# A two-layer graph network on one core: the order of the first loads, and the pace of the sort inside the table stage

## The edit

The first block of x is loaded by itself, before everything else, and its statistics are a group of their own; the groups of seven become one of 1, one of 6 and six of 7. The edge lists are loaded after two loads of weights, the rest of the weights after the small arrays. Only one more group of x follows before the loop over blocks; each later one is issued behind a block's table stores. VectorE works on x before it prepares the edges. The turns of the sort, before two a block in the first three blocks of a sort and one in the others (two: after products 2 and 7; one: after product 3), are one a block after product 7, but for the second sort's first block, which has two. So the first sort's turns stand in blocks 5 to 25 (before 5 to 22), the second's in 28 to 47 (before 25 to 42), and the second sort's opening levels in 26 to 28 (before 23 to 25).

```diff
-        self.first = [(3, 6), (23, 26)]
-        self.segments = 27
+        self.first = [(3, 6), (26, 29)]
+        self.segments = 30
-        for s, b in enumerate((5, 25)):
-            left = self.TURNS
-            while left:
-                n = min(left, 2 if left > self.TURNS - 6 else 1)
-                self.turns_at[s][b] = n
-                left -= n
-                b += 1
+        for s, (b, twice) in enumerate(((5, 0), (28, 1))):
+            for i in range(self.TURNS - twice):
+                self.turns_at[s][b + i] = 2 if i < twice else 1
...
+    FIRST = [0, 1] + list(range(CH, NB + 1, CH))
+    NX = len(FIRST) - 1
...
     # SyncE
+            load_x(0)
+            load_w(0)
+            load_x(1)
+            load_w(1)
             for j, a in enumerate((dst, src, typ)):
                 sp.dma_start(raw[0:EP, j, :], a.rearrange("(p w) -> p w", w=EW)).then_inc(loaded, 16)
-            load_x(0)
-            for g in range(GR):
-                # load of weights g; behind g == 1: wl, w1x, bias_rows, att_rows
...
-            for c in range(1, NCH):
-                load_x(c)
+            # wl, w1x, bias_rows, att_rows
+            for g in range(2, GR):
+                load_w(g)
+            load_x(2)
...
                 table_rows(0, b)
+                if b % CH == 0 and b // CH + 3 < NX:
+                    load_x(b // CH + 3)
...
     # ScalarE, and TensorE in the same way with turn()
-                    if g == 3 and len(turns) == 1:
-                        take_turn(*turns[0])
-                    if g == 7 and len(turns) == 2:
-                        take_turn(*turns[1])
+                    if g == 7 and turns:
+                        take_turn(*turns[-1])
...
     # VectorE
-            dve.wait_ge(loaded, 48)
-            # blocks(0), blocks(1), compose(0), constants
-            statistics(0)
-            inverse_deviation(0)
-            normalised_x(0)
+            for c in range(2):
+                statistics(c)
+                inverse_deviation(c)
+                normalised_x(c)
+            # memsets
+            dve.wait_ge(loaded, 48)
+            # constants, blocks(0), blocks(1), compose(0)
```

More of the change, by code:

```diff
@@ L65, in __init__ @@
         self.hist = [(0, 3), (6, 13)]
-        self.first = [(3, 6), (23, 26)]
-        self.segments = 27
+        self.first = [(3, 6), (26, 29)]
+        self.segments = 30
         self.turns_at = [[0] * nb for _ in range(2)]
-        for s, b in enumerate((5, 25)):
-            left = self.TURNS
-            while left:
-                n = min(left, 2 if left > self.TURNS - 6 else 1)
-                self.turns_at[s][b] = n
-                left -= n
-                b += 1
-            assert b <= nb
+        for s, (b, twice) in enumerate(((5, 0), (28, 1))):
+            for i in range(self.TURNS - twice):
+                self.turns_at[s][b + i] = 2 if i < twice else 1
         steps = [7 * 8 // 2]
@@ L277, in build @@
         dv = sem("dv")
-        x_in = [sem(f"x_in{c}") for c in range(NCH)]
+        x_in = [sem(f"x_in{c}") for c in range(NX)]
         w_in = [sem(f"w_in{g}") for g in range(GR)]
@@ L384, in _, with load_x, load_w @@
         def _(sp):
+            def load_x(c):
+                b0, b1_ = FIRST[c], FIRST[c + 1]
+                if c == NX - 1:
+                    b1_ -= 1
+                sp.dma_start(x_all[:, b0:b1_, :], x[b0 * P:b1_ * P, :].rearrange("(b p) d -> p b d", p=P)).then_inc(x_in[c], 16)
+            def load_w(g):
+                sp.dma_start(wrel[:, 2 * g:2 * g + 2, :, :], wf[2 * g:2 * g + 2, :, :].rearrange("r (c i) o -> i r c o", i=P)).then_inc(w_in[g], 16)
+            load_x(0)
+            load_w(0)
@@ L407, in _ @@
-            for c in range(1, NCH):
-                load_x(c)
-            sp.wait_ge(x_tail_zero, 1)
-            sp.dma_start(x_all[0:N - full_rows, NB - 1, :], x[full_rows:N, :]).then_inc(x_in[NCH - 1], 16)
+            sp.dma_start(wl[:, :, :], wloop.rearrange("(c i) o -> i c o", i=P)).then_inc(w_all, 16)
+            for c in range(2):
+                sp.dma_start(w1x[:, c, 0:DH].rearrange("p (h f) -> p h f", f=F1)[:, :, 0:F_HEAD],
+                             w1[c * P:(c + 1) * P, :].rearrange("i (h f) -> i h f", h=H)).then_inc(w_all, 16)
@@ L412, in table_rows @@
+            for j, b in enumerate((bself, bf, bb, b1)):
+                sp.dma_start(bias_rows[:, j, :], b.partition_broadcast(P)).then_inc(w_all, 16)
+            for j, b in enumerate((att_src, att_dst)):
+                sp.dma_start(att_rows[:, j, :], b.rearrange("h f -> (h f)").partition_broadcast(P)).then_inc(w_all, 16)
+            for g in range(2, GR):
+                load_w(g)
+            load_x(2)
             def table_rows(s, it):
@@ L421, in _ @@
                 table_rows(0, b)
+                if b % CH == 0 and b // CH + 3 < NX:
+                    load_x(b // CH + 3)
+                if b % CH == 0 and b // CH + 3 == NX - 1:
+                    sp.wait_ge(x_tail_zero, 1)
+                    sp.dma_start(x_all[0:N - full_rows, NB - 1, :], x[full_rows:N, :]).then_inc(x_in[NX - 1], 16)
                 if b == plan.segments:
@@ L573, in deviations @@
                 act.wait_ge(var_ready, c + 1)
-                nc.scalar.activation(rstd[:, c * CH:(c + 1) * CH], mv[:, c * CH:(c + 1) * CH, 1], ACT.Sqrt, bias=eps[:, 0:1]).then_inc(std_ready, 1)
+                nc.scalar.activation(rstd[:, FIRST[c]:FIRST[c + 1]], mv[:, FIRST[c]:FIRST[c + 1], 1], ACT.Sqrt, bias=eps[:, 0:1]).then_inc(std_ready, 1)
             def features(b):
@@ L609, in take_segments @@
                 nc.scalar.copy(loc_out[0:n, c % 2, :], bank[2][0:n, P:2 * P]).then_inc(loc_copied, 1)
+            deviations(0)
             act.wait_ge(consts, NCONST)
-            deviations(0)
             features(0)
+            deviations(1)
             h0, h1 = plan.hist[1]
@@ L631, in _ @@
                         take_segments(b - plan.segments - 1)
-                    if g == 4 and b % CH == 3 and b // CH + 1 < NCH:
-                        deviations(b // CH + 1)
+                    if g == 4 and b % CH == 3 and b // CH + 2 < NX:
+                        deviations(b // CH + 2)
             act.sem_inc(hT_again, 1)
@@ L682, in _ @@
             for c in range(NCH):
-                act.wait_ge(var_ready, NCH + c + 1)
+                act.wait_ge(var_ready, NX + c + 1)
                 nc.scalar.activation(rstd[:, c * CH:(c + 1) * CH], mv[:, c * CH:(c + 1) * CH, 1], ACT.Sqrt, bias=eps[:, 0:1]).then_inc(std_ready, 1)
@@ L814, in _ @@
                         turn(*turns[0])
[L815 to L818, removed]
+                    if g == 7 and turns:
+                        turn(*turns[-1])
                     if g == 5 and 0 < b - plan.segments <= NSEG:
@@ L973, in _ @@
             link = Link(dve, dv)
[L974 to L977, removed]
-            dve.wait_ge(loaded, 48)
+            link(V.memset(eps[:, :], EPS))
             def compose(s):
@@ L992, in blocks @@
                 dve.wait_ge(blk_ready, s + 1)
[L994 to L1003, removed]
-            def statistics(c):
[L1006 to L1011, removed]
+            def statistics(c):
+                dve.wait_ge(x_in[c], 32 if c == NX - 1 else 16)
+                b0, n = FIRST[c], FIRST[c + 1] - FIRST[c]
+                for u in range(n):
+                    link(V.bn_stats(stats[:, u, :], x_all[:, b0 + u, :]), wait=u == n - 1)
+                for u in range(n):
+                    link(V.bn_aggr(mvs[:, u, :], stats[:, u, :]), wait=u == n - 1)
+                V.tensor_copy(mv[:, b0:b0 + n, :], mvs[:, 0:n, :]).then_inc(var_ready, 1)
                 dve.wait_ge(var_ready, c + 1)
@@ L1015, in inverse_deviation @@
                 dve.wait_ge(std_ready, c + 1)
-                link(V.reciprocal(rstd[:, c * CH:(c + 1) * CH], rstd[:, c * CH:(c + 1) * CH]))
+                v = rstd[:, FIRST[c]:FIRST[c + 1]]
+                link(V.reciprocal(v, v))
             def normalised_x(b):
@@ L1161, in attention_columns @@
                         link(V.tensor_reduce(to, prod, AX.X, ALU.add))
-            statistics(0)
-            inverse_deviation(0)
-            normalised_x(0)
+            for c in range(2):
+                statistics(c)
+                inverse_deviation(c)
+                normalised_x(c)
+            link(V.memset(keys[0], INFKEY))
+            for s in range(2):
+                link(V.memset(sidx[s][:, T:T + 16], 0), wait=False)
+            dve.wait_ge(loaded, 48)
+            dve.wait_ge(consts, NCONST)
+            link(V.tensor_scalar(thresholds[:, :], thresholds[:, :], 0.5, None, ALU.add), wait=False)
+            link(V.tensor_scalar(pad_key[:, :], pad_key[:, :], 24, (1 << 24) - 1, ALU.logical_shift_left, ALU.bitwise_or), wait=False)
+            link(V.tensor_scalar(iota_p[:, :], iota_p[:, :], 1, None, ALU.bitwise_and))
+            link(V.tensor_scalar(minus_p[:, :], iota_pf[:, :], -1.0, None, ALU.mult), wait=False)
```

(14 more changed lines are left out.)

## What the kernel has to compute

```python
h = maximum(layernorm(x), 0)
# layer 0: one 256x256 projection of every node for each of 16 edge types
proj = einsum('ni,rio->rno', h, Wf)               # the table, forward
m_forward  = segment_sum((proj[etypes, src] + bias_f) / degree(dst), dst)
# backward the same with Wb, and src and dst exchanged
x = x + 2 * (h @ loop_weight) + self_bias + m_forward + m_backward
# layer 1: attention with 8 heads over the same edges
h1 = maximum(layernorm(x), 0) @ W
x = x + softmax_over_incoming_edges(a_src[src] + a_dst[dst]) * h1[src] + bias
```

## Where the time went without the edit

| what | value |
|---|---|
| time, median of 3 runs | 4410.46 us (4404.22 to 4415.27) |
| the profiled execution: time, span | 4414.3 us, 4412.5 us |
| TensorE, matmul busy | 3639.8 us (82% of the span) |
| VectorE busy | 2419.1 us (55%) |
| ScalarE busy | 1651.0 us (37%) |
| GpSimd busy | 2640.4 us (60%) |
| L776, products of the forward table | 706.5 us, 1568 matmuls, 28.0 to 884.0 us |
| L785, turns of the sort | 336 transposes, 138.6 to 788.6 us |

### One profiled run, no edit

The page is one execution under the profiler, slowest core; times in us unless marked ns, Lnnn a source line. Parts: engine busy times, 40 slices in busy tenths (PEclk is TensorE's granted clock), DMA queues, the critical chain, the costliest instruction groups (busy, mean ns, idle before and its releaser), DMA issues.

```text
span 4412.5 us, 48423 instructions
## 1 busy us (share of the span) xinstructions
PE 3639.8 (82%) x11150; PEld 2056.1 (47%) x11150; DVE 2419.1 (55%) x5369; ACT 1651.0 (37%) x3479; POOL 2640.4 (60%) x2650
## 2 busy tenths in 40 slices
PE   5899899989999999987989888885667766677773
PEld 2444444445555555543333333332445555555552
DVE  7667767234444444444333333334567777777777
ACT  1463333312222222223333333332345555555552
POOL 1000000077777777777777777777777777777773
PEclk9999999999999999986565666555777788878876
DMA  6233233366666666664333333334344444444445
GB/s 195 108 142 142 106 139 133 147 218 206 205 205 205 205 205 203 204 163 107 105 105 105 105 105 105 105 105 61 113 120 125 126 126 127 129 127 129 128 124 101
DMA packets 244697, 618.93 MB, mean 140 GB/s; under 512 B 55094, under 2 KB 107466, under 8 KB 244547
## 3 DMA queue, kind: packets, MB, share of 16 engines
q0 software_dynamic: 119808, 330.72, 28.6%
q1 hardware_dynamic: 124738, 286.52, 18.0%
HBM read 388.98 MB, written 228.06 MB: 140 GB/s over the span
## 4 chain that ended last, share of the span: by engine, by line
PE 45%; POOL 23%; issue 11%; DVE 11%; DMA 7%; SPq 1%; ACT 1%; DVEq 0%; ACTq 0%; POOLq 0%
PE bank L829 16%; POOL arena L525 14%; PE bank L776 10%; PE bank L838 10%; PE bank L922 5%; POOL arena L556 3%; POOL wreg L556 3%; DMA arena<-table,sidx 3%; POOL xr L556 2%; DVE arena L1052 2%; DVE arena L1053 2%; DVE arena L1378 2%; PE bank L883 1%; DMA arena<-gtab,sidx 1%; DMA wreg<-gtab,sidx 1%
## 5 line engine op out<-in xcount | busy, mean ns | idle before, releaser
L525 POOL DMA_INDIRECT arena<-table,sidx x1664 | 1614.9, 970 | 1403.8 <-DMA table<-wreg 875.3
L838 PE MATMUL bank<-arena 128*128 128x257 f32 x3328 | 1339.3, 519 | 191.3 <-DMA arena<-table,sidx 116.3
L838 PEld LDWEIGHTS bank<-arena 128*128 128x128 f32 x3328 | 703.9, 239 | 929.0 <-issue 439.1
L829 PE MATMUL bank<-wreg,hT 128*128 128x512 f32 x1568 | 742.3, 596 | 9.8 <-ACT hT L639 9.8
L776 PE MATMUL bank<-wreg,hT 128*128 128x512 f32 x1568 | 706.5, 604 | 19.0 <-ACT wreg L586 18.6
L1244 DVE TENSOR_TENSOR arena<-arena,bank 128x257 f32 x832 | 352.0, 423 | 640.2 <-PE bank L838 578.8
L1244 DVE TENSOR_TENSOR wreg<-wreg,bank 128x257 f32 x832 | 351.9, 423 | 627.4 <-PE bank L838 556.5
L645 ACT COPY wreg<-bank 128x512 f32<-128x512 f32 x392 | 229.8, 586 | 793.2 <-PE bank L829 793.2
L776 PEld LDWEIGHTS bank<-wreg,hT 128*128 128x128 f32 x1568 | 300.6, 195 | 359.3 <-issue 355.1
L1378 DVE TENSOR_TENSOR arena<-arena,bank 128x264 f32 x832 | 355.5, 427 | 199.8 <-PE bank L922 184.6
L586 ACT COPY wreg<-bank 128x512 f32<-128x512 f32 x392 | 229.7, 586 | 468.5 <-PE bank L776 444.3
(11 more groups left out here) (195 smaller groups left out, 3353.2 us busy)
## 6 DMA issues: line engine op xcount, KB each, us to landing
table<-wreg SPq DMA_DIRECT2D x392, 512.0 KB, 3.1
arena<-table,sidx POOLq DMA_INDIRECT x1664, 2.8
wreg<-locd SPq DMA_DIRECT2D x52, 512.0 KB, 4.1
hTd<-hT SPq DMA_DIRECT2D x49, 128.0 KB, 2.6
xin<-hTd SPq DMA_DIRECT2D x49, 128.0 KB, 3.0
xr<-in_x SPq DMA_DIRECT2D x6, 896.0 KB, 11.1
wreg<-segd SPq DMA_DIRECT2D x52, 96.5 KB
arena<-gtab,sidx POOLq DMA_INDIRECT x288, 2.8
```

The source lines that it names most:

```text
L525: pool.indirect_dma_start(rows[:, t % 16, 0:D], None, table[s], bass.IndirectOffsetOnAxis(sidx[s][:, t:t + 1], 0)).then_inc(gathered[t % 1 ...
L829: mm = nc.tensor.matmul(bank[g % 2][:, :], hT[:, 0, c, :], wrel[:, 2 * g:2 * g + 2, c, :], start=(c == 0), stop=(c == 1))
L838: nc.tensor.matmul(bank[4 + u % 4][:, 0:DA], oh[:, u, :], rows[:, u, 0:DA], start=True, stop=True).then_inc(agg_done, 1)
```

## Expected

TensorE was taken to set the table stage's pace, with later stages following in series. Start 15 plus turns 63, less 24 coming back and 2 for loads, gives 52 us: 4358 us, between 4338 and 4388.

## Measured

Run time went down by 1.2%.

The changed kernel takes 4354.61 us (median; 4353.58 to 4361.18) against 4412.57 us of the kernel before on the same chip: a ratio of 0.9875, 95% interval 0.9858 to 0.9892, or 58 us less. The forecast was 4358 us.

A forecast was written before the change was run, and what follows sets the result against it.

The forecast's parts named there:

- TensorE sets the pace, and a gap closed in the table stage shortens the whole: Table stage: TensorE works nearly without a gap except program-order waits, and later stages follow in series; no size of its own.
- The turns: Table stage: TensorE's 43.5 us of waits for VectorE's sort pieces plus 20 us of slow restart; nearly all 63 us go.
- slow restarts: Table stage: TensorE comes out of each longer wait at a lower clock, put at 20 us over the stage.
- The part that comes back: Between the two sorts: VectorE needs 55 us, TensorE's work covers 35; some 20 us of waiting and 4 of restart stay.
- A whole block of time for each piece, so that nearly all the waits go: Sort turns in the table stage: with 15 us for each piece, nearly all of the 63 us should go.
- The start: Before the first table store: one load of x remains ahead of it, about 12 of 14.29 us issuing go; 15 us gained.
- The earlier first product gains nothing by itself: Kernel start: TensorE beginning earlier brings no gain, since the first table store is still behind all weights.
- 2 us for loads of x among the stores: Table stage's blocks: loads of x issued among the table stores may cost 2 us.
- The way to a slower kernel: Five later x loads each hold table stores back 18.6 us: 93 lost against 54 won, about 4450 us; chance of slower 0.03.

## Afterwards

### Why the prediction was right, and where its terms were off

**The outcome.** The kernel became 58 us faster (4412.6 to 4354.6 us; 4358 had been forecast). The larger part is that TensorE no longer waits for VectorE's sort inside the table stage: the new places of the sort's turns alone, on the kernel before, ended the stage at 836.3 us in place of 884.5 and gave 4365.0 us, 48 of the 58 us. The rest is the start: the new order of loads alone ended the stage at 875.2 us and gave 4404.8 us. The two parts add up, 48.2 + 9.4 of 58.3 us in the trace.

**TensorE sets the pace, and a gap closed in the table stage shortens the whole: right from the stage to the whole, only in part inside it.** The stage ended 58.3 us earlier and the span was 59.8 us shorter. Inside the stage the gap at the start was not gained in full (below).

**The turns, forecast as 39 us net (63 of waiting and slow restarts, less 24 that come back between the sorts): the mechanism was right, the size too small; 48 us.** TensorE's waits at the turns fell from 43.5 us to 6.8 us. The part that comes back was mis-sized. The VectorE chain from the last turn of one sort to the first of the next is 55.1 us before (429.85 to 484.92 us) and 55.2 us after (443.81 to 498.98 us), as forecast. Of these, 35 us of TensorE's work at full clock leave 20 us; but these 20 us are waiting and slow restarts together, and the forecast added another 4 us for the restarts. Measured are 9.06 + 6.83 = 15.9 us of waiting, and the matmuls around it at a mean granted clock of 0.89. And before there were 2.9 us of waits for normalised rows in the same place, which the forecast had not counted among what goes. The slow restarts it had put at 20 us, less 4 that return, and that came out: with the new turns alone the stage gained 48.2 us, of which 30.9 us are waits (43.5 + 2.9 before, 9.0 + 6.5 after; the forecast has 43.5 less 20) and 0.8 us lie ahead of the sum of the edge counts, so 16.5 us are matmuls that ran faster. Before, in the three blocks with two turns (140 to 209 us), the mean granted clock was 0.90, between its levels of 1.2 and 2.4 GHz; with the new turns alone TensorE is busy for all of the same 69 us at 1.00, and in the changed kernel it is busy without a gap from 131 to 445 us at 1.00.

**A whole block of time for each piece, so that nearly all the waits go: most of the reason, not all of it.** With the new loads in all three kernels, the stage ended at 875.2 us with the old places of the turns, at 839.8 us with one turn a block after the block's third product (4368.9 us in all), and at 826.2 us with the turn after the eighth. So one a block, with the later second sort that comes with it, is worth 35.3 us, and the place in the block 13.6. The forecast had read the waits as mostly those of two turns in one block, and 30 of the 43.5 us do stand in such blocks. But 14.4 of these are at the first turn of a sort, which waits for the end of the sort's opening, and 8.5 us stand in or just behind the blocks with segments. With one turn a block after the third product 13.8 us at the openings were still there. Behind the last product, the end of the first sort's opening, the counts and the segments fall into TensorE's work instead of in front of a turn.

**The start, forecast as 15 us: the cause was right, and the step from an earlier store to an earlier stage failed; 10 us.** The queue of loads ahead of the first table store is what held the first blocks: with all loads of x put ahead of that store again, and the first product as early as in the changed kernel, TensorE's stall behind it came back (16.8 us in place of 4.3) and the stage ended 7.2 us later. With the new turns in both kernels, the new start let TensorE go on behind that store 15.9 us earlier (59.60 to 43.69 us), as forecast. But it brought the sum of the edge counts forward by 13.2 us (94.81 to 81.65 us), the first turn only by 9.8 (139.49 to 129.72 us) and the end of the stage by 10.1. TensorE in the changed kernel, at the sum of the counts, the products behind it and the first turn:

```profile
81.65 0.66 PE L792 MATMUL bank<-count,ones 125*128 125x49 f32 x2 [3.27 <-DVEq L1182]
82.11 6.32 PE L778 MATMUL bank<-wreg,hT 128*128 128x512 f32 x8
...
129.72 1.04 PE L787 MATMUL bank<-ident,arena 128*128 128x128 f32 x8
```

What took the difference is VectorE: it counts the edges of all blocks from 25.68 to 81.53 us, and began that only 1.4 us earlier than before (27.05). In the kernel before this was done at 86.86 us, 8.7 us ahead of TensorE's sum; now TensorE waits 3.3 us for it and runs the sum and its next eight matmuls in 0.66 and 6.32 us; with the old start they took 0.32 and 3.66 us, 3.0 us less. The forecast had looked at TensorE and the queue, and not at the engine that would become the later one when they were faster. With a long GpSimd memset moved out of the way, the count began 1.30 us earlier, and the first turn came 1.29 us earlier.

**"The earlier first product gains nothing by itself": right.** In the kernel with that memset moved, TensorE's first product began 10.3 us earlier still (6.11 in place of 16.37 us), and the stage ended only 1.9 us earlier.

**2 us for loads of x among the stores: nothing was seen.** ScalarE waits three times for a store, 9.8 us in all, but TensorE only once behind it, 4.3 us, and that is behind the first store.

**The way to a slower kernel, later loads holding back the stores by 18.6 us each: it did not occur.** From 131 to 445 us, in which three of the five later loads are issued, TensorE is busy for every microsecond. The sum of 52 us came close to 58 partly by luck: a start too large by 5 us and turns too small by 9 partly cancelled.

### What to carry to other kernels

When a slower engine hands results to the engine that sets the pace, one hand-over per block, placed behind the block's last work, gave the most here (48 us with both, 14 of them from the place): look in the trace for hand-overs that share a block and for other work of the slower engine that stands just in front of one. A queue that issues loads and stores in one order wants only what the first store's block needs ahead of that store (the loads of x put back there cost 7.2 us of the stage). Before pricing an earlier start, follow each of the other engines to the same point of the program: the one that is second now sets what is gained.

### What the runs showed of the hardware that was not expected

A copy of two numbers per partition by VectorE took 10.44 us in the changed kernel, from 3.60 to 14.04 us, beside a GpSimd memset from 3.42 to 14.02 us; with the memset moved away it took 0.17 us. Where the memset went instead, at 129.53 to 140.14 us, it held another VectorE instruction, a subtract-and-multiply of 128x256 numbers, which took 7.55 us (0.41 us elsewhere) and ended at 140.29 us. Four instructions of the sort that began during the memset were not held to its end: they took 2.36 us together, 1.44 us elsewhere; this was seen once. The Trainium skill's page "SBUF — State Buffer", section "Who interferes with whom", says that VectorE and GpSimd share one pair of ports as an exclusive lock, that a copy or a tensor_scalar may need that pair, and that whoever comes second is blocked for the whole instruction of the other. By that rule, the trace agrees: both held instructions are of these kinds and ended within 0.2 us of the memset. In the changed kernel the memset's place mattered little: with it moved the stage ended 1.9 us earlier, because VectorE then waited 6.2 us for the edge lists.
